# The last step's second layer in one run of 512 columns into two sums, its adds in another order, and other first transfers

## The chip, the cores and the metric

The kernel runs on one core of one Trainium2 chip. The metric is the device time of one execution in microseconds (us), as the median of several runs.

## The reference

An input x of 2 batches x 1024 tokens x 256 features goes through two layers, each added to its own input.

```python
# layer 0: gated experts beside a shared one, D = 256, H = 1024, four experts, two picked per batch
gate_logits = (gate_in @ gate_w + gate_b) * (1.0 + scale) + shift      # gate_in: means of x over tokens
topk_w, topk_i = jax.lax.top_k(softmax(gate_logits), 2)                # one choice for a whole batch
for e in range(4):
    h = gelu(x @ ew1[e] + eb1[e])
    out = out + w_be[:, e][:, None, None] * mask[e][None, :, None] * (h @ ew2[e] + eb2[e])
x = x + out + (gelu(x @ sw1 + sb1) @ sw2 + sb2)
# layer 1: the same numbers read as 256 x 1024, multiplied by a 256 x 256 matrix scaled by the batch's condition
w = weight * cond[:, None, :] / sqrt(256); w = w * rsqrt(sum(w * w, axis=2) + 1e-8)
x = x + einsum('boi,bil->bol', w, x.reshape(2, 256, 1024)).reshape(2, 1024, 256)
```

## The kernel before

Every float32 operand of a large product is split into a high part (fp32r, a cast) and a low part (the difference), and a product is three matmuls: high by high, high by low, low by high (`product`, L781 to L783). Features lie on the 128 partitions, tokens in the free dimension. The tokens are cut into four groups of 512, two to a batch.

The work runs in 12 steps of 8 chunks: 2 steps for each load of weights (the shared expert for both batches takes 4), one group of tokens each. In chunk n TensorE makes the first layer (`first`, six matmuls into a bank `hid`), ScalarE the gelu (L526), VectorE the high and low parts `h_hi` and `h_lo`, and three chunks later TensorE makes the second layer (`second`, into the banks `mlp`). Each engine's order is written out by hand: tables named `after` put side work behind the chunk (step, j). On ScalarE this is the high part of the next weights and inputs (`high_w1`, `high_w2`, `high_x`), on VectorE their low part.

At the start SP's queue issues the transfers of x, of the shared expert's weights in chunks (`w1_raw` five chunks 0 to 4, `w2_raw` two), and of the small inputs `sm`. TensorE makes seven warm-up matmuls on the identity matrix that GpSimd builds, and then `first_of_all`, the first layer of chunk 0.

The second reshape mixes tokens with features. For three of the four groups VectorE transposes blocks of 32 x 32 (`turn_squares`) into `turned`, `move_squares` writes them to DRAM (`squares`) and reads them back with four transfers into `rows` (for the last group's running sum: `last_sums`). ScalarE and VectorE split `rows` (`high_rows`, `low_rows`), TensorE multiplies by the scaled matrix (`conv`), and VectorE adds (`add_rows`). `conv(2)` and `low_rows(2)` are those of the group before the last one, the fourth trip to DRAM.

The last step (step 11) is different: its second layer (`second_last`) takes `h` as the stationary operand and the weights as the moving one, so that its result has tokens on partitions already. It adds up in half banks of 256 columns (`last_rows`), 32 products in all. `mix_last` is its product with the scaled matrix. VectorE first adds `last_sums` (L759), ScalarE takes the high part (L541), VectorE the low part (L765), and after `add_rows(2)` (L638) come the four last adds (L770), each followed by its store.

Of the kernel before, what the change touches and what calls it, by code (L numbers as in the profile page):

```python
# [70 lines left out]
H_RING, HID_RING, G_RING = 4, 4, 3  # L71
WARM_UPS = 7
LAG = 3
# [23 lines left out]
def build(nc, xt, w1s, w1e, w2s, w2e, b1e, small, mod_it, mod_oi, cond_rep, squares, out):  # L97
    with ExitStack() as ctx:
# [16 lines left out]
        w1_lo = sb("w1_lo", [P, 2, HC, DC, P], F32R)  # L115
        w2_hi = sb("w2_hi", [P, 2, HC, D], F32R)
        w2_lo = sb("w2_lo", [P, 2, HC, D], F32R)
        b1 = sb("b1", [P, LOADS, HC])
# [38 lines left out]
        rows = sb("rows", [P, QUARTERS, RUN])  # L157
        last_sums = sb("last_sums", [P, QUARTERS, RUN])
        turned = sb("turned", [P, QUARTERS, RUN])
        rows_hi = sb("rows_hi", [P, IC, HALF], F32R)  # L160
        rows_lo = sb("rows_lo", [P, IC, HALF], F32R)
        ident = sb("ident", [P, P])
        table_warm = sb("table_warm", [P, 1])
        ones = sb("ones", [B, P])
# [15 lines left out]
        dve_step = sem("dve_step")  # L180
        ident_ready = sem("ident_ready")
        consts_ready = sem("consts_ready")
        x_hi_ready = [sem(f"x_hi_ready{g}") for g in range(GROUPS)]
# [41 lines left out]
        last_hi_ready = sem("last_hi_ready")  # L225
        last_lo_ready = sem("last_lo_ready")
        last_rows_added = sem("last_rows_added")
        last_conv_ready = sem("last_conv_ready")
# [23 lines left out]
        def last_rows(r, ic):  # L252
            return (mlp[1] if r == 0 else hid[2:])[ic][:, 0:D]

        def last_conv(r, oc):
# [26 lines left out]
        def _(sp):  # L282
            for c in range(DC):
                sp.dma_start(acc[:, 0, c], xt[:, 0, c]).then_inc(x0_landed[c], 16)
            for k in (1, 2):
                a, z = W1_CHUNKS[k]
                sp.dma_start(w1_raw[:, a:z], w1s[:, a:z]).then_inc(sw1_landed[k], 16)
            sp.dma_start(sm[:], small).then_inc(small_landed, 16)
            sp.dma_start(w2_raw[:, 0:2], w2s[:, 0:2]).then_inc(sw2_landed[0], 16)
            for k in (3, 4):  # L290
                a, z = W1_CHUNKS[k]
                sp.dma_start(w1_raw[:, a:z], w1s[:, a:z]).then_inc(sw1_landed[k], 16)
            sp.dma_start(w2_raw[:, 2:8], w2s[:, 2:8]).then_inc(sw2_landed[1], 16)
            for g in range(1, GROUPS):
# [25 lines left out]
            def move_squares(m):  # L320
                to = last_sums if m == TURN_OF_LAST else rows
                sp.wait_ge(squares_turned, DC * (m + 1))
                sp.dma_start(squares[m], turned[:]).then_inc(squares_stored, 16)
                sp.wait_ge(squares_stored, 16 * (m + 1))
                for of in range(QUARTERS):
                    sp.dma_start(to[:, of], squares[m, SQ * of:SQ * (of + 1)].rearrange("a at f -> at a f")).then_inc(turn_landed, 16)  # L326

# [113 lines left out]
        def _(act):  # L441
            act.dma_start(w1_raw[:, 0:1], w1s[:, 0:1]).then_inc(sw1_landed[0], 16)
            act.wait_ge(ident_ready, 1)
            nc.scalar.activation(table_warm[:], ident[:, 0:1], ACT.Gelu_apprx_tanh)
# [52 lines left out]
            def scale_high(n):  # L497
                act.wait_ge(gelu_ready, n + 1)
                act.wait_ge(h_used, n - H_RING + 1)
                for s, _, _, i0, i1 in pieces(1):  # L500
# [7 lines left out]

            after = {(0, 0): [(high_w1, 3), (high_w2, 0)], (0, 1): [(high_w1, 4)], (0, 2): [(high_w2, 1)],
                     (0, 3): [(high_w2, 2)], (0, 4): [(high_x, 1)], (0, 5): [(high_w2, 3)],  # L510
# [37 lines left out]
        def _(dve):  # L548
# [152 lines left out]
            def scale_low(n):  # L701
# [6 lines left out]
                last.then_inc(h_ready, 1)  # L708

            v.memset(run_sum[:], 0.0).then_inc(dve_step, 1)  # L710
            chain[0] += 1
# [43 lines left out]
            for r in range(RH):  # L755
                dve.wait_ge(last_rows_ready[r], 1)
                for c in range(IC):
                    sums = last_sums[:].rearrange("p q (i r c b) -> p i r q c b", i=IC, r=RH, c=DC)[:, c, r]
                    v.tensor_tensor(last_sum[:, c, last_cols(r)].rearrange("p (c q b) -> p q c b", c=DC, q=QUARTERS),  # L759
                                    last_rows(r, c).rearrange("p (c q b) -> p q c b", c=DC, q=QUARTERS), sums,  # L760
                                    ALU.add).then_inc(last_rows_added, 1)
                for c in range(IC):
                    dve.wait_ge(last_rows_added, IC * r + c + 1)
                    dve.wait_ge(last_hi_ready, IC * r + c + 1)
                    v.tensor_tensor(last_lo[:, c, last_cols(r)], last_sum[:, c, last_cols(r)], last_hi[:, c, last_cols(r)],  # L765
                                    ALU.subtract).then_inc(last_lo_ready, 1)
# [8 lines left out]
        def _(pe):  # L775
            def warm_up(count):
                for _ in range(count):
                    nc.tensor.matmul(hid[0][:, 0:P], ident[:], ident[:], start=True, stop=True)  # L778

# [27 lines left out]
            def second_last(n, r):  # L807
# [8 lines left out]
                for i in range(IC):  # L816
                    at = slice(r * D + i * P, r * D + (i + 1) * P)
                    last = product(last_rows(r, i), h_hi[:, q, at], h_lo[:, q, at], w2_hi[:, w, j], w2_lo[:, w, j],
                                   j == 0, j == HC - 1)
                if j == HC - 1:  # L820
# [30 lines left out]
            EXPERT_LOADS = [(3, j) for j in (2, 3, 4, 5)]  # L851

            pe.wait_ge(ident_ready, 1)
            warm_up(WARM_UPS)


# [176 lines left out]
```

## Time and profile before

| | |
|---|---|
| median of 3 runs | 274.12 us (273.74 to 274.19) |
| the profiled execution | 273.65 us, its span 271.9 us |
| TensorE matmuls | 266.6 us busy, 98% of the span |
| TensorE weight loads | 227.1 us, 84% |
| VectorE | 184.8 us, 68% |
| ScalarE | 115.0 us, 42% |
| GpSimd | 21.6 us, 8% |

The span runs from the first to the last instruction of the program in the profile; the 1.75 us by which the execution is longer lie around it. The chain of work that ended last is 89% TensorE. Matmuls overlap in the records (a 512-column one is shown with 0.39 us and the next starts 0.23 us later), so their pace is read from their starts. The profile's row of slices gives the granted TensorE clock as full throughout.

### The profile page before, as it was taken

What the parts mean: (1) busy time and instruction counts of PE and PEld (TensorE: products, weight loads), DVE (VectorE), ACT (ScalarE), POOL (GpSimd) and SP (SyncE); (2) the same over time, 40 slices, a digit from 0 to 9 for tenths busy, and PEclk for the clock granted to TensorE, in tenths of its full rate; (3) what the DMA queues carried; (4) which work ended last, traced back from release to release, by engine and by line L of the source; (5) the groups of instructions that cost most, each with busy time, mean ns of one, the idle gap of its engine ahead of it and who ended that gap; (6) DMA issues with size and microseconds to landing.
All of it is one profiled execution on the core that took longest, in us unless ns stands there. A gap on an engine that the chain in (4) does not pass through costs nothing.

```text
span 271.9 us, 3824 instructions
## 1 busy us (share of the span) xinstructions
PE 266.6 (98%) x1292; PEld 227.1 (84%) x1292; DVE 184.8 (68%) x389; ACT 115.0 (42%) x211; POOL 21.6 (8%) x63
## 2 busy tenths in 40 slices
PE   7999999999999999999999999999999999999994
PEld 6788888788788888888888888889999988889984
DVE  3795879463698479856558658559989565639265
ACT  4753232222556564444444422247523341366630
POOL 2400000258700000000100000000000000000000
PEclk9999999999999999999999999999999999999999
DMA  6940000003404400340000421220021200131204
GB/s 184 382 172 2 0 1 0 2 0 127 185 2 154 157 0 22 139 155 2 2 2 2 155 112 47 93 68 2 2 77 66 76 21 2 78 135 55 96 31 154
DMA packets 8192, 20.17 MB, mean 74 GB/s; under 512 B 1376, under 2 KB 4192, under 8 KB 7136
## 3 DMA queue, kind: packets, MB, share of 16 engines
q1 hardware_dynamic: 7872, 19.46, 20.0%
q8 instruction: 23, 0.38, 0.6%
q10 hardware_dynamic: 288, 0.26, 0.3%
q14 instruction: 9, 0.07, 0.1%
HBM read 15.52 MB, written 4.19 MB: 73 GB/s over the span
## 4 chain that ended last, share of the span: by engine, by line
PE 89%; DVE 4%; DMA 3%; ACT 1%; issue 1%; SPq 1%; POOL 0%; DVEq 0%; POOLq 0%
PE hid L781 15%; PE mlp L781 14%; PE mlp L782 14%; PE mlp L783 14%; PE hid L783 14%; PE hid L782 14%; DMA rows<-squares_dram 2%; PE hid L778 1%; DMA squares_dram<-turned 1%; DVE acc L664 1%; DVE h_lo L705 1%; SPq L326 1%; DVE acc L638 1%; DVE turned L624 0%; DVE rows_lo L630 0%
## 5 line engine op out<-in xcount | busy, mean ns | idle before, releaser
L526 ACT ACTIVATE gelu<-hid,b 128x512 f32<-128x512 f32 x64 | 44.1, 690 | 93.7 <-PE hid L783 92.0
L742 DVE CAST h_hi<-gelu 128x512 fp32r<-128x512 f32 x88 | 37.5, 426 | 62.5 <-ACT gelu L526 62.1
L781 PE MATMUL hid<-x_hi,w_hi 128*128 128x512 f32 (+1 forms) x190 | 72.2, 380 | 0.0
L782 PE MATMUL hid<-x_lo,w_hi 128*128 128x512 f32 (+1 forms) x190 | 71.9, 378 | 0.0
L783 PE MATMUL hid<-x_hi,w_lo 128*128 128x512 f32 (+1 forms) x190 | 71.8, 378 | 0.0
L781 PE MATMUL mlp<-h_hi,w_hi 128*128 128x512 f32 (+1 forms) x176 | 66.4, 377 | 0.0
L783 PE MATMUL mlp<-h_hi,w_lo 128*128 128x512 f32 (+1 forms) x176 | 66.4, 377 | 0.0
L782 PE MATMUL mlp<-h_lo,w_hi 128*128 128x512 f32 (+1 forms) x176 | 66.3, 377 | 0.0
L744 DVE TENSOR_TENSOR h_lo<-gelu,h_hi 128x512 fp32r<-128x512 f32 x88 | 61.6, 700 | 3.0
L781 PEld LDWEIGHTS hid<-x_hi,w_hi 128*128 128x128 f32 x190 | 35.7, 188 | 6.5 <-DVE w_lo L671 0.4
L783 PEld LDWEIGHTS hid<-x_hi,w_lo 128*128 128x128 f32 x190 | 35.7, 188 | 6.3
L782 PEld LDWEIGHTS hid<-x_lo,w_hi 128*128 128x128 f32 x190 | 35.7, 188 | 6.0
L526 ACT ACTIVATE gelu<-hid,sm 128x512 f32<-128x512 f32 x32 | 22.0, 687 | 42.7 <-PE hid L783 42.3
L781 PEld LDWEIGHTS mlp<-h_hi,w_hi 128*128 128x128 f32 x176 | 33.0, 188 | 5.8 <-DVE w_lo L676 0.2
L783 PEld LDWEIGHTS mlp<-h_hi,w_lo 128*128 128x128 f32 x176 | 33.0, 188 | 5.7
L782 PEld LDWEIGHTS mlp<-h_lo,w_hi 128*128 128x128 f32 x176 | 33.0, 188 | 5.6
L664 DVE SCALAR_TENSOR_TENSOR acc<-mlp,coef,acc 128x170 f32<-128x170 f32 (+2 forms) x58 | 15.9, 337 | 0.0
L705 DVE SCALAR_TENSOR_TENSOR h_lo<-gelu,coef,h_hi 128x170 fp32r<-128x170 f32 (+1 forms) x24 | 8.0, 390 | 10.1 <-ACT h_hi L502 10.1
L696 DVE TENSOR_TENSOR w_lo<-w_raw,w_hi 128x512 fp32r<-128x512 f32 x16 | 11.8, 736 | 0.1
L488 ACT ACTIVATE w_hi<-w_raw 128x512 fp32r<-128x512 f32 x16 | 10.0, 623 | 4.3 <-DMA w_raw<-in_w1e_dram 4.3
L476 ACT ACTIVATE acc<-acc,bias 128x170 f32<-128x170 f32 (+2 forms) x32 | 10.9, 391 | 0.0
L698 DVE TENSOR_TENSOR w_lo<-w_raw,w_hi 128x512 fp32r<-128x512 f32 x16 | 10.9, 684 | 0.0
(139 smaller groups left out, 196.1 us busy)
## 6 DMA issues: line engine op xcount, KB each, us to landing
w_raw<-in_w1e_dram SPq DMA_DIRECT2D x4, 1024.0 KB, 4.8
w_raw<-in_w2e_dram SPq DMA_DIRECT2D x4, 1024.0 KB, 4.9
squares_dram<-turned SPq DMA_DIRECT2D x4, 512.0 KB, 2.6
acc<-in_xt_dram SPq DMA_DIRECT2D x3, 512.0 KB, 9.4
rows<-squares_dram SPq DMA_DIRECT2D x12, 128.0 KB
out_dram<-acc SPq DMA_DIRECT2D x6, 256.0 KB, 2.1
w_raw<-in_w1s_dram SPq DMA_DIRECT2D x3, 256.0 KB, 5.6
w_raw<-in_w2s_dram SPq DMA_DIRECT2D x1, 768.0 KB, 7.8
```

The lines of the kernel that those rows point to most:

```text
L476: last = nc.scalar.activation(to, to, ACT.Identity, bias=bias[:, c, b, s:s + 1])
L488: last = nc.scalar.activation(w1_hi[:, u, q], w1_raw[:, q], ACT.Copy)
L526: nc.scalar.activation(gelu[:, n % G_RING], hid_bank(n)[:], ACT.Gelu_apprx_tanh, bias=by).then_inc(gelu_ready, 1)
L664: last = v.scalar_tensor_tensor(out=to, in0=of, scalar=coef[:, b, k:k + 1], in1=to, op0=ALU.mult, op1=ALU.add)
L696: v.tensor_tensor(w1_lo[:, u, q], w1_raw[:, q], w1_hi[:, u, q], ALU.subtract).then_inc(w1_ready, 1)
L698: v.tensor_tensor(w2_lo[:, u, q], w2_raw[:, q], w2_hi[:, u, q], ALU.subtract).then_inc(w2_ready, 1)
L705: last = v.scalar_tensor_tensor(out=of_block(h_lo[:, n % H_RING], i0, i1), in0=of_block(gelu[:, n % G_RING], i0, i1), scalar=coef[:, B - 1 ...
L742: v.tensor_copy(h_hi[:, n % H_RING], gelu[:, n % G_RING]).then_inc(h_hi_ready, 1)
L744: v.tensor_tensor(h_lo[:, n % H_RING], gelu[:, n % G_RING], h_hi[:, n % H_RING], ALU.subtract).then_inc(h_ready, 1)
L781: nc.tensor.matmul(to, s_hi, m_hi, start=first, stop=False)
L782: nc.tensor.matmul(to, s_hi, m_lo, start=False, stop=False)
L783: return nc.tensor.matmul(to, s_lo, m_hi, start=False, stop=final)
```

## The change

It has four parts, beside a wider layout of `w2_hi` and `w2_lo` (one buffer `w2_both`, in which the two lie side by side for each chunk).

1. `second_last`: the matmuls high by high and high by low become one of 512 columns, into the two halves of a bank; low by high stays, into the first half. The second half is a sum of its own, and VectorE adds the two halves and `last_sums` in two adds (`last_part`).
2. The last adds: VectorE adds for both r first, and takes the four low parts after them.
3. The read-back from DRAM is still four transfers of 128 KB, each now for 32 partitions with four runs of 1 KB, in place of 128 partitions with one run.
4. The start: the warm-ups (eight now) read a buffer that VectorE sets; `sm` is issued from ScalarE's queue; SP waits for earlier landings before it issues the w1 chunks 3 and 4 and the rest of w2; ScalarE's `after` table is shifted.

```diff
@@ start of SP's queue
-            sp.dma_start(sm[:], small).then_inc(small_landed, 16)
             sp.dma_start(w2_raw[:, 0:2], w2s[:, 0:2]).then_inc(sw2_landed[0], 16)
+
             for k in (3, 4):
                 a, z = W1_CHUNKS[k]
+                sp.wait_ge(sw1_landed[k - 2], 16)
                 sp.dma_start(w1_raw[:, a:z], w1s[:, a:z]).then_inc(sw1_landed[k], 16)
+            sp.wait_ge(sw2_landed[0], 16)
             sp.dma_start(w2_raw[:, 2:8], w2s[:, 2:8]).then_inc(sw2_landed[1], 16)
@@ move_squares
-                for of in range(QUARTERS):
-                    sp.dma_start(to[:, of], squares[m, SQ * of:SQ * (of + 1)].rearrange("a at f -> at a f")).then_inc(turn_landed, 16)
+                for at in range(QUARTERS):
+                    sp.dma_start(to[SQ * at:SQ * (at + 1)],
+                                 squares[m, :, at].rearrange("(of a) f -> a of f", of=QUARTERS)).then_inc(turn_landed, 16)
@@ ScalarE
             act.dma_start(w1_raw[:, 0:1], w1s[:, 0:1]).then_inc(sw1_landed[0], 16)
+            act.dma_start(sm[:], small).then_inc(small_landed, 16)
...
-            after = {(0, 0): [(high_w1, 3), (high_w2, 0)], (0, 1): [(high_w1, 4)], (0, 2): [(high_w2, 1)],
+            after = {(0, 0): [(high_w2, 0)], (0, 1): [(high_w1, 3)], (0, 2): [(high_w1, 4), (high_w2, 1)],
@@ VectorE
+            v.memset(warm[:], 1.0).then_inc(warm_ready, 1)
             v.memset(run_sum[:], 0.0).then_inc(dve_step, 1)
...
                 for c in range(IC):
                     sums = last_sums[:].rearrange("p q (i r c b) -> p i r q c b", i=IC, r=RH, c=DC)[:, c, r]
-                    v.tensor_tensor(last_sum[:, c, last_cols(r)].rearrange("p (c q b) -> p q c b", c=DC, q=QUARTERS),
-                                    last_rows(r, c).rearrange("p (c q b) -> p q c b", c=DC, q=QUARTERS), sums,
+                    v.tensor_tensor(last_part[:, r, c].rearrange("p (c q b) -> p q c b", c=DC, q=QUARTERS),
+                                    last_rows_lo(r, c).rearrange("p (c q b) -> p q c b", c=DC, q=QUARTERS), sums,
+                                    ALU.add).then_inc(last_part_added, 1)
+                for c in range(IC):
+                    dve.wait_ge(last_part_added, IC * r + c + 1)
+                    v.tensor_tensor(last_sum[:, c, last_cols(r)], last_rows(r, c), last_part[:, r, c],
                                     ALU.add).then_inc(last_rows_added, 1)
+            for r in range(RH):
                 for c in range(IC):
                     dve.wait_ge(last_rows_added, IC * r + c + 1)
@@ TensorE
-                    nc.tensor.matmul(hid[0][:, 0:P], ident[:], ident[:], start=True, stop=True)
+                    nc.tensor.matmul(hid[0][:, 0:P], warm[:], warm[:], start=True, stop=True)
...
-                    last = product(last_rows(r, i), h_hi[:, q, at], h_lo[:, q, at], w2_hi[:, w, j], w2_lo[:, w, j],
-                                   j == 0, j == HC - 1)
+
+                    if j < HC - 1:
+                        nc.tensor.matmul(last_rows_both(r, i), h_hi[:, q, at], w2_both[:, w, j].rearrange("p s d -> p (s d)"),
+                                         start=(j == 0), stop=False)
+                    last = nc.tensor.matmul(last_rows(r, i), h_lo[:, q, at], w2_hi[:, w, j], start=False, stop=False)
+                    if j == HC - 1:
+                        last = nc.tensor.matmul(last_rows_both(r, i), h_hi[:, q, at],
+                                                w2_both[:, w, j].rearrange("p s d -> p (s d)"), start=False, stop=True)
...
+            pe.wait_ge(warm_ready, 1)
+            warm_up(WARM_UPS)
             pe.wait_ge(ident_ready, 1)
-            warm_up(WARM_UPS)
```

On TensorE, at the end of `second_last` (names: out<-moving operand, stationary operand, width of the result), there stood before, for the last chunk (from its second product on):

```order
L781 MATMUL mlp<-w_hi,h_hi 128x256
L782 MATMUL mlp<-w_lo,h_hi 128x256
L783 MATMUL mlp<-w_hi,h_lo 128x256
L781 MATMUL hid<-w_hi,h_hi 128x256 [waits h_ready]
L782 MATMUL hid<-w_lo,h_hi 128x256
L783 MATMUL hid<-w_hi,h_lo 128x256
L781 MATMUL hid<-w_hi,h_hi 128x256
L782 MATMUL hid<-w_lo,h_hi 128x256
L783 MATMUL hid<-w_hi,h_lo 128x256
L781 MATMUL mlp<-rows_hi,mod_hi 128x512 [waits rows_ready,acc_ready,mod_ready]
```

and there stands now:

```order
L842 MATMUL mlp<-w_both,h_lo 128x256 [waits h_ready]
L844 MATMUL mlp<-w_both,h_hi 128x512
L842 MATMUL mlp<-w_both,h_lo 128x256
L844 MATMUL mlp<-w_both,h_hi 128x512
L842 MATMUL hid<-w_both,h_lo 128x256 [waits h_ready]
L844 MATMUL hid<-w_both,h_hi 128x512
L842 MATMUL hid<-w_both,h_lo 128x256
L844 MATMUL hid<-w_both,h_hi 128x512
L801 MATMUL mlp<-rows_hi,mod_hi 128x512 [waits rows_ready,acc_ready,mod_ready]
```

Of the three matmuls of a product two are left, with the same number of columns, and `conv(2)`, the 512-column matmul on `rows_hi`, follows as before. In the chunks ahead of the last one the 512-column matmul comes first.

On VectorE, behind `low_rows(2)`, there stood before:

```order
L630 TENSOR_TENSOR rows_lo<-rows,rows_hi 128x512 [waits rows_hi_ready] x2
L759 TENSOR_TENSOR turned<-mlp,last_sums 128x4x2x32 [waits last_rows_ready0,turn_landed]
L759 TENSOR_TENSOR turned<-mlp,last_sums 128x4x2x32
L765 TENSOR_TENSOR x_lo<-turned,x_hi 128x256 [waits last_hi_ready,last_rows_added] x2
L759 TENSOR_TENSOR turned<-hid,last_sums 128x4x2x32 [waits last_rows_ready1]
L759 TENSOR_TENSOR turned<-hid,last_sums 128x4x2x32
L765 TENSOR_TENSOR x_lo<-turned,x_hi 128x256 [waits last_hi_ready,last_rows_added] x2
L638 SCALAR_TENSOR_TENSOR acc<-mlp,norm,rows 128x512 [waits conv_ready,norm_ready]
```

and there stands now:

```order
L644 TENSOR_TENSOR rows_lo<-rows,rows_hi 128x512 [waits rows_hi_ready] x2
L774 TENSOR_TENSOR last_part<-mlp,last_sums 128x4x2x32 [waits last_rows_ready0,turn_landed]
L774 TENSOR_TENSOR last_part<-mlp,last_sums 128x4x2x32
L779 TENSOR_TENSOR turned<-mlp,last_part 128x256 [waits last_part_added] x2
L774 TENSOR_TENSOR last_part<-hid,last_sums 128x4x2x32 [waits last_rows_ready1]
L774 TENSOR_TENSOR last_part<-hid,last_sums 128x4x2x32
L779 TENSOR_TENSOR turned<-hid,last_part 128x256 [waits last_part_added] x2
L785 TENSOR_TENSOR x_lo<-turned,x_hi 128x256 [waits last_hi_ready,last_rows_added] x4
L652 SCALAR_TENSOR_TENSOR acc<-mlp,norm,rows 128x512 [waits conv_ready,norm_ready]
```

Four adds of 256 columns are new, and the low parts of r = 0, which stood ahead of the wait for r = 1, stand behind it.

On ScalarE, from the end of the first inputs' high parts on, there stood before (`sw2_landed0` is the first part of w2, `sw1_landed3` and `sw1_landed4` the w1 chunks 3 and 4):

```order
L526 ACTIVATE gelu<-hid,sm 128x512 [waits small_landed,hidden_ready]
L457 ACTIVATE w_hi<-w_raw 128x512 [waits sw1_landed3]
L462 ACTIVATE w_hi<-w_raw 128x512 [waits sw2_landed0]
L526 ACTIVATE gelu<-hid,sm 128x512 [waits hidden_ready]
L457 ACTIVATE w_hi<-w_raw 128x512 [waits sw1_landed4]
L526 ACTIVATE gelu<-hid,sm 128x512 [waits hidden_ready]
L462 ACTIVATE w_hi<-w_raw 128x512 [waits sw2_landed1]
```

and there stands now:

```order
L540 ACTIVATE gelu<-hid,sm 128x512 [waits small_landed,hidden_ready]
L476 ACTIVATE w_both<-w_raw 128x2x256 [waits sw2_landed0]
L540 ACTIVATE gelu<-hid,sm 128x512 [waits hidden_ready]
L471 ACTIVATE w_hi<-w_raw 128x512 [waits sw1_landed3]
L540 ACTIVATE gelu<-hid,sm 128x512 [waits hidden_ready]
L471 ACTIVATE w_hi<-w_raw 128x512 [waits sw1_landed4]
L476 ACTIVATE w_both<-w_raw 128x2x256 [waits sw2_landed1]
```

The high part of w2's first chunk has moved ahead of that of w1 chunk 3, and the second gelu now waits for neither of w1's chunks 3 and 4.

## Rows read from the trace of the kernel before

**Rows 1.** The page: the span, and TensorE's busy time with its share.

```profile
span 271.9 us, 3824 instructions
...
PE 266.6 (98%) x1292; PEld 227.1 (84%) x1292; DVE 184.8 (68%) x389; ACT 115.0 (42%) x211; POOL 21.6 (8%) x63
```

**Rows 2.** Timeline of VectorE and TensorE, first 7.5 us: start, duration, instruction, releaser.

```profile
0.81 0.09 DVE L710 MEMSET run_sum<- 128x36 f32 x1 [0.81 <-PEq L1018]
...
6.29 0.42 DVE L671 TENSOR_TENSOR w_lo<-w_raw,w_hi 128x256 fp32r<-128x256 f32 x1
...
1.52 3.36 PE L778 MATMUL hid<-ident 128*128 128x128 f32 x14 [1.52 <-POOL ident L358]
...
5.81 0.63 PE L894 MATMUL hid<-x_hi,w_hi 128*128 128x512 f32 x1
6.24 0.52 PE L896 MATMUL hid<-x_hi,w_lo 128*128 128x512 f32 x1
6.59 0.63 PE L899 MATMUL hid<-x_lo,w_hi 128*128 128x512 f32 x2
7.05 0.40 PE L781 MATMUL hid<-x_hi,w_hi 128*128 128x512 f32 x1
```

**Rows 3.** Timeline of ScalarE, VectorE and TensorE, 9 to 13.6 us.

```profile
9.18 0.63 ACT L457 ACTIVATE w_hi<-w_raw 128x512 fp32r<-128x512 f32 x1 [1.24 <-DMA w_raw<-in_w1s_dram]
...
10.37 0.70 DVE L676 TENSOR_TENSOR w_lo<-w_raw,w_hi 128x512 fp32r<-128x512 f32 x1 [1.16 <-ACT w_hi L462]
...
12.05 0.68 DVE L671 TENSOR_TENSOR w_lo<-w_raw,w_hi 128x512 fp32r<-128x512 f32 x1
...
10.71 0.39 PE L782 MATMUL hid<-x_lo,w_hi 128*128 128x512 f32 x1
...
13.59 0.40 PE L781 MATMUL hid<-x_hi,w_hi 128*128 128x512 f32 x1
```

**Rows 4.** Transfers issued between 3.0 and 3.5 us: count, KB, us to landing.

```profile
w_raw<-in_w2s_dram SPq DMA_DIRECT2D x1, 256.0 KB, 5.4
```

**Rows 5.** Timeline of TensorE: its pace, and the start of `conv(2)`.

```profile
25.16 0.39 PE L781 MATMUL mlp<-h_hi,w_hi 128*128 128x512 f32 x1
...
256.36 0.28 PE L781 MATMUL mlp<-w_hi,h_hi 128*128 128x256 f32 x1
...
261.99 0.28 PE L783 MATMUL hid<-w_hi,h_lo 128*128 128x256 f32 x1
262.49 0.47 PE L781 MATMUL mlp<-rows_hi,mod_hi 128*128 128x512 f32 x1 [0.22 <-DVE rows_lo L630]
```

**Rows 6.** The last read-back in the chain that ended last: start, duration, what.

```profile
254.46 6.51 DMA rows<-squares_dram
```

**Rows 7.** Stretches: length, busy (count) PE, PEld, DVE, ACT, POOL; clock, DMA share, GB/s.

```profile
254.40:260.50 6.10, 6.10 (x48) 5.84 (x47) 2.02 (x6) 2.91 (x8) 0.00 (x0) 1.00 0.25 85
...
267.70:270.50 2.80, 0.67 (x6) 0.46 (x4) 1.43 (x4) 0.00 (x0) 0.00 (x0) 1.00 0.99 345
```

**Rows 8.** Stores issued in the last 6 us: count, KB each, us to landing.

```profile
out_dram<-acc SPq DMA_DIRECT2D x3, 128.0 KB, 2.2
```

**Rows 9.** Timeline of ScalarE and VectorE from 257 us to the end.

```profile
257.28 1.10 ACT L502 ACTIVATE h_hi<-gelu,coef 128x170 fp32r<-128x170 f32 x3
...
258.41 1.01 DVE L705 SCALAR_TENSOR_TENSOR h_lo<-gelu,coef,h_hi 128x170 fp32r<-128x170 f32 x3 [1.81 <-ACT h_hi L502]
261.65 1.29 DVE L630 TENSOR_TENSOR rows_lo<-rows,rows_hi 128x512 fp32r<-128x512 f32 x2 [2.23 <-ACT rows_hi L467]
262.86 0.75 DVE L759 TENSOR_TENSOR turned<-mlp,last_sums 128x256 f32<-128x256 f32 x2
263.83 0.76 DVE L765 TENSOR_TENSOR x_lo<-turned,x_hi 128x256 fp32r<-128x256 f32 x2 [0.22 <-ACT x_hi L541]
...
266.16 1.40 DVE L638 SCALAR_TENSOR_TENSOR acc<-mlp,norm,rows 128x512 f32<-128x512 f32 x2
...
268.26 0.87 DVE L770 SCALAR_TENSOR_TENSOR acc<-mlp,norm,turned 128x256 f32<-128x256 f32 x2
```

More of the change, by code:

```diff
@@ L71 @@
 H_RING, HID_RING, G_RING = 4, 4, 3
-WARM_UPS = 7
+WARM_UPS = 8
 LAG = 3
@@ L115, in build @@
         w1_lo = sb("w1_lo", [P, 2, HC, DC, P], F32R)
-        w2_hi = sb("w2_hi", [P, 2, HC, D], F32R)
-        w2_lo = sb("w2_lo", [P, 2, HC, D], F32R)
+        w2_both = sb("w2_both", [P, 2, HC, 2, D], F32R)
+        w2_hi, w2_lo = w2_both[:, :, :, 0], w2_both[:, :, :, 1]
         b1 = sb("b1", [P, LOADS, HC])
@@ L158, in build @@
         last_sums = sb("last_sums", [P, QUARTERS, RUN])
+        last_part = sb("last_part", [P, RH, IC, D])
         turned = sb("turned", [P, QUARTERS, RUN])
@@ L162, in build @@
         ident = sb("ident", [P, P])
+        warm = sb("warm", [P, P])
         table_warm = sb("table_warm", [P, 1])
@@ L181, in build @@
         ident_ready = sem("ident_ready")
+        warm_ready = sem("warm_ready")
         consts_ready = sem("consts_ready")
@@ L226, in build @@
         last_lo_ready = sem("last_lo_ready")
+        last_part_added = sem("last_part_added")
         last_rows_added = sem("last_rows_added")
@@ L253, in last_rows, with last_rows_both, last_rows_lo @@
             return (mlp[1] if r == 0 else hid[2:])[ic][:, 0:D]
+        def last_rows_both(r, ic):
+            return (mlp[1] if r == 0 else hid[2:])[ic][:]
+        def last_rows_lo(r, ic):
+            return last_rows_both(r, ic)[:, D:]
         def last_conv(r, oc):
```

## The prediction

> **What bounds the kernel now.** I read the page first, then the paces on TensorE, then the two ends. TensorE is busy for 98% of the 271.9 us [rows 1], so the middle is a gapless stream and only three things can move the end: the time before the stream is dense, the number and length of its matmuls, and what follows its last one. Pace, from starts: 51 steps of 512 columns lie between 13.59 and 25.16, 0.227 us each [rows 3, 5]; 47 steps of 256 columns between 256.36 and 261.99, 0.120 us each [rows 5].
>
> At the start, the warm-ups wait 1.52 us for GpSimd's identity matrix and run 3.36 us, to 4.88. The first real streams are slow: 5.81 to 6.24 is 0.43 us for 512 columns, the 1.2 GHz level; the next takes 0.35, and from 6.59 on the pace is 0.23, the 2.4 GHz level [rows 2]. Then from the start at 10.71 to that at 13.59 there are 11 steps, which take 2.88 us in place of 2.52 at the pace of 7.05 to 10.71 (16 steps in 3.66) [rows 2, 3]: 0.35 us lost. Their cause is ScalarE's queue: w1 chunk 3 was waited for until 9.18, behind it stood w2's first chunk and the second gelu, so VectorE's low parts of w2 (10.37, after 1.16 idle) and of w1 chunk 3 (12.05 to 12.73) came late [rows 3].
>
> At the end, `second_last` issues its last matmul at 261.99, and `conv(2)` starts at 262.49 instead of 262.11, for it waits for `rows_lo` [rows 5]. That one goes back through VectorE (261.65) [rows 9] to the read-back, which landed 6.51 us after 254.46, at 260.97 [rows 6]. Meanwhile the DMA share is 0.25 at 85 GB/s, as of four engines of sixteen, against 0.99 in the final stores [rows 7]. ScalarE had been free since 258.38, VectorE since 259.42 [rows 9]. From 261.65 VectorE works nearly without a pause to 269.13: it, not TensorE, sets the end [rows 9].
>
> **The change, part by part.**
>
> *Start, order and landings: -0.35.* w2's first part lands at 3.07 + 5.4 = 8.5 at the latest [rows 4], so its high part can be made at 8.5 to 9.2, the second gelu at 9.2 to 9.9, and w1 chunk 3 follows at 9.9 to 10.5 even if it lands as late as 9.18 [rows 3]. VectorE then has low w2 by 9.9, h by 11.0, low w1 chunk 3 by 11.7, before TensorE asks at 12.5. Chunk 4, which the second gelu no longer precedes, is asked for at 18, the rest of w2 at about 17. SP's three new waits hold back issues by 1.5 to 3.5 us, but the two transfers in flight keep the engines fed for most of that; the inputs of the next groups are needed after 20 us. If the queue does run dry, 3 us of slack absorb it. So both small stalls go: 0.35, bounds 0 and 0.36.
>
> *Warm-ups: -0.2.* VectorE is at work at 0.81 [rows 2]; setting 128 x 128 numbers there takes no more than some 0.2 us, so the warm-ups begin near 1.05, 0.45 earlier. Eight take 3.36 x 8 / 7 = 3.8 us and end at 4.9, as now. If the clock rises 0.45 earlier too, about half of that is won on streams at half pace, 0.22; VectorE's low w1 chunk 1, done at 6.71 [rows 2], limits it to 0.3. If its moment is not tied to the first matmul, nothing is won in a given run. I take 0.2, bounds 0 and 0.3.
>
> *`sm` from ScalarE's queue: +0.05.* 37 KB now travel beside the first x. Bounds 0 and 0.2.
>
> *Merged matmuls.* A product takes 3 x 0.120 = 0.360 now; 0.227 + 0.120 = 0.347 then; 32 products save 0.43. Lower bound 0 (the per-matmul part stays). `second_last` then ends its stream at 261.69 instead of 262.11.
>
> The Trainium skill's page "TensorE: Matmul & The Clock Gate" ("Back-to-back issue gap") gives N / 2.4 + 2.5 ns for an isolated matmul, 109 ns for 256 columns; by it a merge would save only 2.5 ns, 0.08 us for 32. The trace shows 120 and 227, so about 13 ns for each matmul beside its columns [rows 3, 5], and the sum goes by those.
>
> *Read-back.* Nothing in the trace shows a transfer to 32 partitions. Bounds for the landing: as now, 260.97; or as the 128 KB stores, 2.2 us after issue [rows 8], that is 256.7. I take the latter, as the same bytes in the same runs of 1 KB, with 32 in place of 4 as the outermost count of the source, should spread as others do. The page "DMA: Bandwidth & Descriptors" ("Why a DMA increments its semaphore by 16 and not by 1") says that the number of engines is the largest up to 16 that divides the outermost counts of both sides: 4 before, 16 now.
>
> *The tail: -0.7.* With rows there by 258.4, ScalarE makes `rows_hi` at 258.4 to 259.55 and VectorE `rows_lo` at 259.45 to 260.75, all under TensorE's stream. `conv(2)` starts at 261.69, 0.80 earlier, and needs 2.88 us (262.49 to 265.37), `mix_last` 2.84: the last result at about 267.7. VectorE can start its adds when r = 0 is complete, about 261.2. Eight adds instead of four, at 0.35 each (0.75 for two that overlap) [rows 9], end at 264.05; that is 4 x 0.35 = 1.4 more work on the engine that sets the end, and what pays for it is the 2.1 us (260.75 against 262.86) by which it can be free earlier. Four low parts at 0.34: 265.4; no wait for ScalarE between them, as its high parts lag by one step only. `add_rows(2)` 1.35: 266.8; four last adds 1.65: 268.45, against 269.13. Gain 0.68. `mix_last` would start at 264.57, and its first low part is there at 264.4, its second at 264.75 (asked for at 264.9): no stall, but the margin is 0.1. The final stores shift along. Bounds: without the merge gain 0.3; with every add at 0.30 0.9.
>
> Sum: -0.35 - 0.2 + 0.05 - 0.7 = -1.2. The profiled execution is 273.65 us, so 272.45; the median of the runs is 0.47 higher, and the change should shift it alike: 272.9.
>
> **The rivals.**
> - *Forecast as above:* 272.9, own range 272.5 to 273.3. Chance 0.60.
> - *The read-back stays slow (32 partitions as target).* Then VectorE starts `rows_lo` at 261.65 as now, and the four extra adds stand on the path: 262.94 + 8 x 0.35 + 4 x 0.34 + 1.35 + 1.65 = 270.1, 1.0 later than 269.13; less 0.5 at the start: 274.6. It decides from a landing after 259.2, since low rows end 2.0 after a landing (260.97 to 262.94) and are wanted at 261.2; at 260.4 the whole 1.2 is gone. For it: nothing shows this shape. Against: 0.25 of 16 engines is what a split over the count of 4 gives. Chance 0.08.
> - *The merge saves nothing* (the weight load, or two writes to one bank, costs the 13 ns): `last_rows_ready` 0.4 later, tail -0.3, total -0.85: 273.3. Against: the 13 ns are the same at 256 and 512 columns. Chance 0.12.
> - *The waits on SP's queue starve the start*, or `sm` delays x: the 0.5 of the start is lost and up to 0.5 more: 273.4 to 273.9. For: the engines are kept full now only because everything is issued at once. Against: ScalarE, not the DMA engines, made TensorE wait. Chance 0.13.
> - *More at the start* (x and w1 land sooner, the clock rises at once): 272.4. Chance 0.07.
>
> **How the numbers follow.** A difference of 0.2% (0.55 us) is about what can be told from none: faster is below 273.57. The forecast, the merge rival and the last one are faster; of the starved start half is same, a little slower. Faster 0.80, same 0.11, slower 0.09. Likeliest 272.9. The range takes in the rivals but the slow read-back and the worst of the starved start: 272.3 to 273.7.
>
> **What would show it.** Read-back landing near 256.7 with a DMA share well over 0.25; no idle before `conv(2)`; a step from 512 to 256 and back of 0.347; VectorE's new adds 0.35 apart and starting near 261; 11 steps after 10.7 us in 2.5; warm-ups from 1.05. Wrong if `rows_hi` waits for a DMA after 258.4, if `mix_last` waits for low parts, or if a gelu before 20 us waits for a landing.

## The result, and the profile after

The changed kernel takes 272.79 us as the median of 6 runs (272.26 to 272.96), against 274.14 us (273.74 to 274.2) of the kernel before on the same chip: the ratio is 0.9957, with a 95% interval of 0.9946 to 0.9967. Forecast were 272.9 us and a range of 272.3 to 273.7. The profiled execution took 272.69 us, its span is 270.9 us, 0.96 us less than the 271.86 of before.

The trace after divides this well. From the gelu of chunk 8 to that of chunk 88 (the first of the last step) ScalarE takes 211.76 us in the trace of before, of after, and of each of the ten kernels below. The stretch takes the same time in all twelve, so all differences lie in front of it or behind it. The rows are the gelu of chunk 88, before and after:

```profile
237.12 0.69 ACT L526 ACTIVATE gelu<-hid,b 128x512 f32<-128x512 f32 x1 [2.03 <-PE hid L783]
```

```profile
236.74 0.69 ACT L540 ACTIVATE gelu<-hid,b 128x512 f32<-128x512 f32 x1 [2.03 <-PE hid L803]
```

At that gelu the changed kernel is 0.38 us ahead. The last add ended 32.01 us after it before and 31.28 after, 0.73 less; the end of the span comes 2.74 us behind the last add before and 2.88 after, 0.14 more.

**The start after.** TensorE's timeline, answering to [rows 2, 3]:

```profile
1.05 3.79 PE L798 MATMUL hid<-warm 128*128 128x128 f32 x16 [1.05 <-DVE warm L724]
4.68 0.77 PE L921 MATMUL hid<-x_hi,w_hi 128*128 128x512 f32 x1
5.25 0.63 PE L923 MATMUL hid<-x_hi,w_lo 128*128 128x512 f32 x1
...
6.19 0.42 PE L923 MATMUL hid<-x_hi,w_lo 128*128 128x512 f32 x1
6.45 0.63 PE L926 MATMUL hid<-x_lo,w_hi 128*128 128x512 f32 x2
6.92 0.40 PE L801 MATMUL hid<-x_hi,w_hi 128*128 128x512 f32 x1
...
8.32 0.50 PE L801 MATMUL hid<-x_hi,w_hi 128*128 128x512 f32 x1
8.66 0.39 PE L802 MATMUL hid<-x_lo,w_hi 128*128 128x512 f32 x1
...
12.31 0.39 PE L803 MATMUL mlp<-h_hi,w_both 128*128 128x512 f32 x1
12.54 0.39 PE L801 MATMUL hid<-x_hi,w_hi 128*128 128x512 f32 x1
```

The warm-ups begin 0.47 earlier, the pace of 2.4 GHz stands from the start at 6.45, against 6.59 before, and the late step between 12.4 and 12.8 is gone (0.23 from 12.31 to 12.54). But a new one is there: 8.32 to 8.66 is 0.34 for 512 columns, 0.11 late. This is the first matmul of the third chunk, which waits for w1 chunk 2. Two rows of the transfer that brings it, issued near 2.1 us (count, KB, us to landing), before and after, show that it came later, at 6.9 in place of 6.2:

```profile
w_raw<-in_w1s_dram SPq DMA_DIRECT2D x1, 256.0 KB, 4.1
```

```profile
w_raw<-in_w1s_dram SPq DMA_DIRECT2D x1, 256.0 KB, 4.8
```

The granted clock doesn't tell the two levels apart here. In this stretch of the trace of before (columns as in [rows 7]) it reads 1.00, while a step of 512 columns takes 0.43 us [rows 2]; the levels are read from the steps.

```profile
5.00:6.00 1.00, 1.00 (x3) 0.82 (x4) 1.00 (x3) 0.33 (x1) 0.00 (x0) 1.00 0.98 184
```

**The end after.** Timeline of ScalarE, VectorE and TensorE, answering to [rows 5, 9]:

```profile
256.77 1.09 ACT L516 ACTIVATE h_hi<-gelu,coef 128x170 fp32r<-128x170 f32 x3
257.77 1.13 ACT L481 ACTIVATE rows_hi<-rows 128x512 fp32r<-128x512 f32 x2
...
258.82 1.29 DVE L644 TENSOR_TENSOR rows_lo<-rows,rows_hi 128x512 fp32r<-128x512 f32 x2
261.05 0.76 DVE L774 TENSOR_TENSOR last_part<-mlp,last_sums 128x256 f32<-128x256 f32 x2 [0.94 <-PE mlp L844]
...
263.71 1.42 DVE L785 TENSOR_TENSOR x_lo<-turned,x_hi 128x256 fp32r<-128x256 f32 x4
265.05 1.40 DVE L652 SCALAR_TENSOR_TENSOR acc<-mlp,norm,rows 128x512 f32<-128x512 f32 x2
266.37 0.87 DVE L790 SCALAR_TENSOR_TENSOR acc<-hid,norm,turned 128x256 f32<-128x256 f32 x2
267.15 0.87 DVE L790 SCALAR_TENSOR_TENSOR acc<-mlp,norm,turned 128x256 f32<-128x256 f32 x2
...
255.84 0.39 PE L840 MATMUL mlp<-w_both,h_hi 128*128 128x512 f32 x1
256.07 0.28 PE L842 MATMUL mlp<-w_both,h_lo 128*128 128x256 f32 x1
...
260.08 0.28 PE L842 MATMUL mlp<-w_both,h_lo 128*128 128x256 f32 x1
...
261.48 0.39 PE L801 MATMUL mlp<-rows_hi,mod_hi 128*128 128x512 f32 x1
```

`rows_hi` waits for no DMA, `conv(2)` follows with no idle time 1.01 earlier than before, and VectorE works from 261.05 to 268.02 without a pause. It still sets the end. Twelve products lie between 255.84 and 260.08, 0.353 us each; before, the twelve that began at 256.36 took 0.359. The read-back's last transfer was issued at 253.72 and landed at 256.80; the row of all twelve read-backs into `rows` (KB each, median us to landing) and the stretch with most of it (columns as in [rows 7]):

```profile
rows<-squares_dram SPq DMA_DIRECT2D x12, 128.0 KB, 2.9
```

```profile
254.40:256.40 2.00, 2.00 (x11) 1.68 (x10) 1.01 (x3) 1.03 (x4) 0.00 (x0) 1.00 0.55 156
```

### The profile page after: what moved, and what is told of

Same layout as the page of the kernel before. It is cut to its first block, busy times and chain, and to the rows that moved or that the text cites. A ratio compares the mean times of both kernels' runs of the same rounds, so it can differ in the third digit from the quotient of the medians.

```text
span 270.9 us, 3769 instructions
## 1 busy us (share of the span) xinstructions
PE 266.2 (98%) x1262; PEld 225.5 (83%) x1262; DVE 185.8 (69%) x394; ACT 114.7 (42%) x211; POOL 22.5 (8%) x63
## 4 chain that ended last, share of the span: by engine, by line
PE 96%; DVE 2%; issue 0%; DVEq 0%
PE hid L801 15%; PE hid L803 15%; PE hid L802 15%; PE mlp L801 15%; PE mlp L803 15%; PE mlp L802 15%; PE hid L798 1%; PE hid L840 1%; PE mlp L840 1%; PE mlp L842 1%; PE hid L842 1%; DVE last_part L774 1%; DVE acc L652 0%; DVE acc L790 0%; DVE turned L779 0%; PE hid L921 0%
## 5 line engine op out<-in xcount | busy, mean ns | idle before, releaser
L757 DVE CAST h_hi<-gelu 128x512 fp32r<-128x512 f32 x88 | 38.3, 435 | 60.5 <-ACT gelu L540 60.2
L803 PE MATMUL mlp<-h_hi,w_both 128*128 128x512 f32 (+1 forms) x176 | 66.4, 377 | 0.0
L801 PE MATMUL mlp<-h_hi,w_both 128*128 128x512 f32 (+1 forms) x176 | 66.4, 377 | 0.0
L802 PE MATMUL mlp<-h_lo,w_both 128*128 128x512 f32 (+1 forms) x176 | 66.3, 377 | 0.0
L803 PEld LDWEIGHTS mlp<-h_hi,w_both 128*128 128x128 f32 x176 | 33.0, 188 | 5.7
L802 PEld LDWEIGHTS mlp<-h_lo,w_both 128*128 128x128 f32 x176 | 33.0, 188 | 5.7
L801 PEld LDWEIGHTS mlp<-h_hi,w_both 128*128 128x128 f32 x176 | 33.0, 188 | 5.6
L710 DVE TENSOR_TENSOR w_lo<-w_raw,w_hi 128x512 fp32r<-128x512 f32 x16 | 11.0, 684 | 0.1
L712 DVE TENSOR_TENSOR w_both<-w_raw,w_both 128x512 fp32r<-128x512 f32 x16 | 10.9, 684 | 0.0
```

The lines of the kernel that those rows point to most:

```text
L710: v.tensor_tensor(w1_lo[:, u, q], w1_raw[:, q], w1_hi[:, u, q], ALU.subtract).then_inc(w1_ready, 1)
L712: v.tensor_tensor(w2_lo[:, u, q], w2_raw[:, q], w2_hi[:, u, q], ALU.subtract).then_inc(w2_ready, 1)
L757: v.tensor_copy(h_hi[:, n % H_RING], gelu[:, n % G_RING]).then_inc(h_hi_ready, 1)
L801: nc.tensor.matmul(to, s_hi, m_hi, start=first, stop=False)
L802: nc.tensor.matmul(to, s_hi, m_lo, start=False, stop=False)
L803: return nc.tensor.matmul(to, s_lo, m_hi, start=False, stop=final)
```

## The experiments

Each kernel is the changed one with the edit shown, unless another is named. Ratios are to the kernel before on the same chip. The last three columns come from the one profiled run of each kernel: "last add" is its end counted from the gelu of chunk 88, and "end" that of the span; "start" is the gelu of chunk 8, counted from the start of the span. The medians come from four sets of runs, each with the kernel before beside it, which has 274.14 ("changed"), 273.93 (the four kernels from "three matmuls" to "r = 0 first"), 273.98 ("changed, again", "no waits on SP", "old transfers" and "old warm-ups") and 274.28 (the other two). So medians are compared within a set, and ratios across them.

| kernel | median, us | ratio (95%) | start | last add | end |
|---|---|---|---|---|---|
| before | 273.93 to 274.28 | 1 | 25.36 | 32.01 | 34.75 |
| changed | 272.79 | 0.9957 (0.9946 to 0.9967) | 24.98 | 31.28 | 34.16 |
| changed, again | 272.85 | 0.9963 (0.9947 to 0.9978) | 24.62 | 31.28 | 34.25 |
| three matmuls | 272.34 | 0.9940 (0.9923 to 0.9956) | 25.11 | 31.33 | 33.66 |
| old read-back | 274.26 | 1.0018 (1.0003 to 1.0032) | 24.99 | 32.92 | 35.72 |
| before, new read-back alone | 272.87 | 0.9966 (0.9953 to 0.9979) | 25.05 | 31.33 | 33.68 |
| r = 0 first | 272.08 | 0.9931 (0.9915 to 0.9947) | 25.13 | 31.07 | 33.44 |
| no waits on SP | 273.71 | 0.9990 (0.9965 to 1.0015) | 27.06 | 31.28 | 34.19 |
| old transfers | 273.34 | 0.9983 (0.9969 to 0.9997) | 25.20 | 31.28 | 34.09 |
| old warm-ups | 272.84 | 0.9957 (0.9941 to 0.9973) | 24.73 | 31.27 | 34.05 |
| old order on ScalarE | 273.20 | 0.9961 (0.9948 to 0.9974) | 25.36 | 31.28 | 34.26 |
| r = 0 first, w2 waits | 272.12 | 0.9925 (0.9904 to 0.9946) | 24.65 | 31.07 | 33.46 |

The theory was that of the prediction: the early read-back pays in the tail, where VectorE sets the end. Its rival was that the merged matmuls pay. For the start the theory was that ScalarE's order made the late step, the rival that SP's new waits are what helps.

**Three matmuls again.** The merge undone, with four adds; VectorE's part of the edit is left out here.

```diff
-                        nc.tensor.matmul(last_rows_both(r, i), h_hi[:, q, at], w2_both[:, w, j].rearrange("p s d -> p (s d)"), ...)
...
-                    last = nc.tensor.matmul(last_rows(r, i), h_lo[:, q, at], w2_hi[:, w, j], start=False, stop=False)
+                    last = product(last_rows(r, i), h_hi[:, q, at], h_lo[:, q, at], w2_hi[:, w, j], w2_lo[:, w, j], j == 0, j == HC - 1)
```

> The changed kernel with the merge alone undone: three matmuls of 256 columns for each product again, and four adds in place of eight. Theory (the early read-back pays in the tail, and VectorE sets the end there; the merge gives TensorE 0.2 us and VectorE's four more adds take it back): conv(2) starts about 0.2 us later than the 261.48 of the changed kernel, VectorE then has idle time before its last adds, TensorE sets the end, last add ends near 268.0 as in the changed kernel, span 270.9 within 0.15, and no difference in the median. Rival (the merge is what pays): span longer by 0.4 us or more, 271.3.

The last add is at 31.33, 0.05 behind the changed kernel's, where no difference was expected. What I had not expected is that the end is 0.5 us earlier (33.66 against 34.05 to 34.26 in the six traces with the changed kernel's tail), and the median with it, by the ratios: 0.9940 against 0.9957 and 0.9963, though the intervals overlap. Timeline of VectorE and SP's queue in this kernel:

```profile
264.08 1.54 DVE L652 SCALAR_TENSOR_TENSOR acc<-mlp,norm,rows 128x512 f32<-128x512 f32 x2
265.59 0.48 DVE L786 SCALAR_TENSOR_TENSOR acc<-hid,norm,turned 128x256 f32<-128x256 f32 x1
...
267.71 0.48 DVE L786 SCALAR_TENSOR_TENSOR acc<-mlp,norm,turned 128x256 f32<-128x256 f32 x1 [0.22 <-PE mlp L799]
...
264.86 1.15 SPq L345 DMA_DIRECT2D out_dram<-acc  x2
```

and of SP's queue in the changed kernel:

```profile
265.82 1.30 SPq L345 DMA_DIRECT2D out_dram<-acc  x2
267.17 1.43 SPq L356 DMA_DIRECT2D out_dram<-acc  x3
```

VectorE is now ahead of TensorE and waits for it. So `add_rows(2)` ends, and its two stores of 256 KB leave, 1 us earlier, ahead of the last store. In the changed kernel 1 MB of stores goes out in a heap. DMA share and GB/s of the second behind each last add (268.5 to 269.5), in the changed kernel and in this one:

```profile
268.50:269.50 1.00, 0.00 (x0) 0.00 (x0) 0.00 (x0) 0.00 (x0) 0.00 (x0) 1.00 1.05 345
```

```profile
268.50:269.50 1.00, 0.00 (x0) 0.00 (x0) 0.00 (x0) 0.00 (x0) 0.00 (x0) 1.00 0.64 216
```

The transfer that lands last took 2.3 us from its issue in the changed kernel (SP's third small store, issued at 268.15) and 1.9 in this one (ScalarE's store, issued at 268.23):

```profile
out_dram<-acc SPq DMA_DIRECT2D x1, 128.0 KB, 2.3
```

```profile
out_dram<-acc ACTq DMA_DIRECT2D x1, 128.0 KB, 1.9
```

In the changed kernel the last to land is not the store of the last add. SP's third small store belongs to the third add, which ended at 267.63; it was issued 0.5 later, as SP's issues come 0.48 to 0.50 apart and the adds 0.39. The merge with its four adds brings 0.05 us to the last add and costs 0.5 behind it. That this is the stores' crowding is read from these rows; no run changed the stores alone.

**The old read-back.**

```diff
-                for at in range(QUARTERS):
-                    sp.dma_start(to[SQ * at:SQ * (at + 1)],
-                                 squares[m, :, at].rearrange("(of a) f -> a of f", of=QUARTERS)).then_inc(turn_landed, 16)
+                for of in range(QUARTERS):
+                    sp.dma_start(to[:, of], squares[m, SQ * of:SQ * (of + 1)].rearrange("a at f -> at a f")).then_inc(turn_landed, 16)
```

> The changed kernel with the read-back for 128 partitions with one run of 1 KB each, as before. Theory: the read-back lands 6.5 us after its last issue near 254.1, at 260.6; rows_lo starts at 261.3, and all eight adds stand behind it: last add ends near 269.6 in place of 268.0, span 272.5, 1.5 us longer, so slower than the kernel before in the tail. Rival (TensorE sets the end, the read-back costs only the wait before conv(2)): 0.4 us longer, span 271.3.

Span 272.46, last add at 32.92: 1.64 us behind the changed kernel's. VectorE's timeline has the eight adds behind the wait:

```profile
261.49 1.29 DVE L643 TENSOR_TENSOR rows_lo<-rows,rows_hi 128x512 fp32r<-128x512 f32 x2 [2.58 <-ACT rows_hi L480]
262.70 0.75 DVE L773 TENSOR_TENSOR last_part<-mlp,last_sums 128x256 f32<-128x256 f32 x2
```

The theory holds (span 272.5 and last add near 269.6 expected, 269.66 measured), and the kernel is slower than before, by 0.33 us, even with the new start: the four extra adds stand on the path as soon as the read-back is late.

**The new read-back alone,** in the kernel before.

> The kernel before with the new read-back alone. Theory: conv(2) starts at 262.11 in place of 262.49, VectorE's four adds and four low parts have slack, last add ends near 268.5 in place of 269.1, span 271.3 in place of 271.9, so 0.6 us faster than before. Rival (the merge is what pays): 0.2 us or nothing.

VectorE's timeline has `rows_lo` early and the last add waiting for TensorE:

```profile
259.03 1.29 DVE L631 TENSOR_TENSOR rows_lo<-rows,rows_hi 128x512 fp32r<-128x512 f32 x2
267.65 0.48 DVE L771 SCALAR_TENSOR_TENSOR acc<-mlp,norm,turned 128x256 f32<-128x256 f32 x1 [0.22 <-PE mlp L784]
```

The last add is 0.68 earlier than before, nearly all of the 0.73 of the whole change; the end is 1.07 earlier, since here too the stores spread. More than the whole tail's gain (0.59) comes from this one edit, and the other tail edits give 0.5 of it back.

The median is 1.06 us below that of before, where 0.6 was expected, and the ratio, 0.9966, can't be told from the changed kernel's 0.9957 and 0.9963: the other three parts together bring nothing that these runs can tell. Three matmuls, beside it on the same chip, divides them. The two kernels have the same tail (last add 31.33 in both, end 33.66 and 33.68) and differ in the start, and the one with the new start is 0.53 us faster by the medians (272.34 against 272.87; the intervals just touch). So the new start is worth about 0.5 us, and the merge with its adds about takes it back.

**r = 0 first.** The order of the last chunks in `second_last`.

```diff
-            for r in range(RH):
-                for n in range(N_LAST - LAG, N_LAST):
-                    second_last(n, r)
-            for r in range(RH):
-                second_last(N_LAST, r)
+            for n, r in [(N_LAST - 3, 0), (N_LAST - 2, 0), (N_LAST - 1, 0), (N_LAST - 3, 1), (N_LAST - 2, 1),
+                         (N_LAST, 0), (N_LAST - 1, 1), (N_LAST, 1)]:
+                second_last(n, r)
```

> The changed kernel with r = 0 of the last chunk made before the last two chunks of r = 1. Theory: VectorE, which sets the end, gets r = 0 complete 0.7 us sooner (260.35 in place of 261.05) with no later r = 1, TensorE's stream is as long as now; last add is then set by TensorE's last matmul (267.01 plus 0.3) and ends near 267.75 in place of 268.02: 0.27 us faster, span 270.6. Rival (TensorE sets the end already): no change, span 270.9.

VectorE's first and last adds in its timeline:

```profile
260.50 0.76 DVE L774 TENSOR_TENSOR last_part<-mlp,last_sums 128x256 f32<-128x256 f32 x2 [0.24 <-PE mlp L844]
...
267.48 0.48 DVE L790 SCALAR_TENSOR_TENSOR acc<-mlp,norm,turned 128x256 f32<-128x256 f32 x1 [0.23 <-PE mlp L803]
```

The last add comes 0.21 earlier (0.27 expected) and now waits for TensorE, and the end 0.72 earlier, again by the stores. With this order the merge brings its 0.2 us: end 33.44 against 33.66 with three matmuls in the old order. Three matmuls in the new order were not run; in the old one their last add already waits for TensorE.

**The changed kernel again,** on the chip of the kernels without SP's waits, with the old transfers and with the old warm-ups.

> The changed kernel again, on the chip of the three runs beside it. Both theories: 1.1 to 1.4 us faster than the kernel before, and in the profile 34.16 us from the gelu of the last step's first chunk to the end of the span, since what follows that gelu repeats within 0.02 us from run to run.

End at 34.25, expected 34.16; the last add agrees to the hundredth, so the stores behind it vary by 0.1. The ratio is 0.9963: 1.13 us faster than before.

**No waits on SP.**

```diff
-                sp.wait_ge(sw1_landed[k - 2], 16)
...
-            sp.wait_ge(sw2_landed[0], 16)
```

> The changed kernel without SP's three waits for earlier landings; sm still comes from ScalarE's queue and ScalarE's order is the new one. Theory (ScalarE's order removed the stall near 12.8 us, the waits do nothing for TensorE): TensorE has no late step between 10.7 and 13.6 us, w1 chunk 4 is there by 10.5 instead of 11.7, the time is that of the changed kernel within 0.15 us. Rival (all transfers at once make the first ones late, and the waits are what helps): w2's first part and w1 chunk 2 land later and the kernel is 0.3 us slower.

The result is on the rival's side: the median is 0.86 us above that of the changed kernel beside it, with runs from 272.75 to 276.34 against 272.42 to 273.65, though the intervals of the two ratios overlap. The profiled run is one of the long ones, 274.80, 1.1 us above its own median. The landing of w1 chunk 2, and TensorE's waits, in this trace:

```profile
w_raw<-in_w1s_dram SPq DMA_DIRECT2D x1, 256.0 KB, 6.8
```

```profile
PE hid L799 <- DVE w_lo L683: 1.7, 1, 1.7
```

The chunk was issued at 2.12, as always, but landed at 8.9, in the changed kernel's two traces at 6.9 and 6.3. That what is issued behind it while it is in flight can hold it up fits this. One trace doesn't show it: in three others with everything issued at once it landed at 6.2, 6.4 and 7.1.

**The old transfers and the old order on ScalarE,** and **the old order on ScalarE alone.** The edit of the order is shown; the first kernel has the old transfers too (`sm` from SP's queue, no waits there).

```diff
-            after = {(0, 0): [(high_w2, 0)], (0, 1): [(high_w1, 3)], (0, 2): [(high_w1, 4), (high_w2, 1)],
+            after = {(0, 0): [(high_w1, 3), (high_w2, 0)], (0, 1): [(high_w1, 4)], (0, 2): [(high_w2, 1)],
```

> The changed kernel with the first transfers and ScalarE's order as before: sm from SP's queue, no waits there, w1 chunk 3 ahead of w2's first chunk. The new warm-ups stay. Theory: the late steps at 11.2 and 12.4 to 12.8 us return and cost 0.35 us, 0.3 to 0.4 slower than the changed kernel. Rival (the start's gain is that of the clock alone): no difference.

> The changed kernel with ScalarE's old order (w1 chunk 3 ahead of w2's first chunk, chunk 4 ahead of the third gelu), SP's waits kept. Theory of the prediction (ScalarE's order alone made the late step near 12.8 us): it comes back and costs 0.3 us, as much as undoing the transfers too (0.5). Rival (SP's waits carry the whole gain of the start): no difference from the changed kernel.

With both undone the median is 0.49 us above that of the changed kernel beside it (the intervals overlap here too). In its profiled run chunk 2 landed at 7.09, and TensorE lost 0.33 at 7.98 and 0.11 at 8.55:

```profile
7.98 0.39 PE L801 MATMUL hid<-x_hi,w_lo 128*128 128x512 f32 x1
8.55 0.50 PE L799 MATMUL hid<-x_hi,w_hi 128*128 128x512 f32 x1 [0.17 <-DVE w_lo L683]
8.88 0.39 PE L800 MATMUL hid<-x_lo,w_hi 128*128 128x512 f32 x1
```

No late step follows at 12.4, where one was expected; it may be the same delay, paid at one place or at the other. With the order alone undone the late step is back, in this timeline (0.37 and 0.33 in place of 0.23):

```profile
12.42 0.39 PE L803 MATMUL mlp<-h_hi,w_both 128*128 128x512 f32 x1
12.79 0.50 PE L801 MATMUL hid<-x_hi,w_hi 128*128 128x512 f32 x1
13.12 0.39 PE L802 MATMUL hid<-x_lo,w_hi 128*128 128x512 f32 x1
```

but the ratio, 0.9961, is that of the changed kernel (0.9957, 0.9963). So the order is worth about 0.25 in a trace and nothing that these medians can tell. As far as they tell, the transfers carry the start's gain, SP's waits above all.

**The old warm-ups,** seven on the identity matrix from 1.52 us.

> The changed kernel with the warm-ups as before: seven, on the identity matrix, from 1.52 us. Theory: TensorE's pace doubles later by up to 0.45 us in most runs, so the median is about 0.2 us slower and the runs spread over more than a microsecond, as those of the kernel before and of the kernel with the new read-back alone do, against 0.4 to 0.7 with the early warm-ups. Rival (the moment does not follow the first matmul): no difference in median or spread.

No difference is seen: the ratio is 0.9957, and the median that of the changed kernel beside it, 272.84 against 272.85. The runs spread over 0.7 us, those of the changed kernel over 1.2, so the part of the theory on the spread fell. A gain of 0.2 us is too small for these runs to rule out.

**w2's first part waits too,** with r = 0 first.

```diff
+            sp.wait_ge(sw1_landed[1], 16)
             sp.dma_start(w2_raw[:, 0:2], w2s[:, 0:2]).then_inc(sw2_landed[0], 16)
```

> The kernel with r = 0 first, and w2's first part issued only when w1 chunk 1 has landed. Theory (what is in flight behind w1 chunk 2 delays it, and TensorE's third chunk hangs on it): chunk 2 lands by 6.2 us in place of 6.3 to 6.9, w2's first part by 8.7, in time for its use near 11 us; median 0 to 0.3 us faster than the kernel with r = 0 first alone, 1.9 to 2.1 faster than before, and runs within 0.3 us of each other. Rival (w2 comes too late): TensorE waits for its low part at 11 us and the kernel is 0.3 slower.

Chunk 2 landed at 6.03, the earliest of all, w2 at 8.19, and TensorE waited for neither. The row of chunk 2:

```profile
w_raw<-in_w1s_dram SPq DMA_DIRECT2D x1, 256.0 KB, 3.9
```

The profiled span is the shortest, 269.87. The runs lie within 0.73 us, where 0.3 was expected. The ratio, 0.9925, can't be told from the 0.9931 of r = 0 first, but by the ratios both are 0.7 to 1.0 us better than the changed kernel.

## Why the prediction was right, and where its steps were not

The time (272.9, measured 272.79) and the direction hold, and so does the main mechanism, the early read-back. But four steps of the sum were off, and that the time agrees to 0.1 us is partly luck. The sum was made for the profiled execution, 272.45 from 273.65; that took 272.69, a gain of 0.96 and not 1.2 (0.38 at the start, 0.59 in the tail). The median was put 0.47 above it, as before, and lies 0.10 above it. The two misses nearly cancel, and beside the kernel before on another chip the gain is 1.13 us, not 1.35.

- *Tail, -0.7.* To the last add it is -0.73. Counted with the start's 0.38, VectorE began its adds 0.2 late (261.05; forecast 261.2 before the start's gain), as the merge saved less; the adds are 0.33 apart and not 0.35, which made it good, and the end of VectorE is at 268.02 (268.45 less the start's 0.38 is 268.07). The read-back's landing, 256.80, meets the 256.7 forecast by luck: it took 3.1 us from the last issue, not the 2.2 of the stores, but that issue came at 253.72 and not at 254.46. It had 1 us to spare.
- *"The final stores shift along"* failed. They cost 0.14 more than before, and 0.5 more than in a kernel whose VectorE has slack. The row with a DMA share of 0.99 in the last 2.8 us [rows 7] was read only as a proof that stores use all engines. It fits as well that the last store stands behind 1 MB.
- *Merged matmuls, 0.43 for 32 products.* Measured 0.006 a product, 0.2 for 32. The term used the pace of 0.227 from a stretch of 512-column matmuls alone; in the merged stretch a 512-column one takes 0.227 to 0.241 by the starts, 0.236 on average, and a 256-column one 0.117. The bound of 0 for the merge was as near as the forecast. And since VectorE sets the end, TensorE's 0.2 is worth nothing without another order.
- *Order and landings, -0.35.* The late step went and the profiled start is 0.38 ahead, and the two kernels with the same tail put the whole start at 0.53 by the medians, near the 0.5 forecast for it. But the cause was only half seen. The waits were counted as a risk; the run without them is 0.86 us slower by the medians, and the one with the old order alone isn't slower by the ratio. In the trace of before chunk 2 happened to land early, at 6.2, and what that landing can cost in other runs did not show. The rival that the waits starve the start had the sign wrong.
- *Warm-ups, -0.2.* Nothing in the medians, which can't tell 0.2 from none. In twelve traces the first stream at full pace begins between 5.1 and 6.9 us. Among those with warm-ups from 1.05 us it begins as early as 5.12 and as late as 6.90, among those from 1.52 at 5.25, 6.14 and 6.59: the 0.47 us doesn't show beside that. So the lower bound, that the moment isn't tied to the first matmul, is the nearer. The Trainium skill's page "TensorE: Matmul & The Clock Gate" ("What's actually happening") says that the point of transition varies from run to run, as it depends on a phase that the kernel's start doesn't reset. These traces agree in that it varies, by 1.8 us.
- *`sm` from ScalarE's queue, +0.05.* x's first half landed at 3.85 to 4.29, before 4.02: too small to tell.

The rule on engines for a DMA (the Trainium skill, "DMA: Bandwidth & Descriptors", "Why a DMA increments its semaphore by 16 and not by 1") held. Before, the read-back stood at a DMA share of 0.25 for 6.1 us and landed at 260.97 [rows 6, 7]; after, its four transfers, issued from 252.40 to 253.72, landed at 254.99, 255.70, 256.18 and 256.80. Its rival, a slow transfer to 32 partitions, is out. The other rule, N / 2.4 + 2.5 ns for an isolated matmul (the Trainium skill, "TensorE: Matmul & The Clock Gate", "Back-to-back issue gap"), would have the merge save 0.08 us. In this stream the trace has 113 to 120 ns at 256 columns and 226 to 241 at 512, and the merge saved 0.2.

What stays open is whether and by how much w1 chunk 2 is held up by the transfers issued behind it, and why a 512-column matmul takes 0.236 in the merged stretch and 0.227 in the middle of the kernel.

## What to carry to other kernels

Work taken from a saturated engine and given to another pays only if that one has slack at that very place; look at the last microseconds engine by engine, the stores' queue included, before a matmul is traded for adds. The outermost count of both sides of a DMA is worth a look wherever the DMA share stands at a simple fraction such as 0.25. At the start, waits that hold later loads back are worth a try where the next chunk hangs on an early landing. Measure them over many runs, since a single trace of the start is one draw. And undo each part of a change by itself: here one of the four brought nearly all that the whole did.

## What the runs showed of the hardware that was not expected

- The landing of one early transfer varied by 2.9 us. The same 256 KB issued at 2.12 us took 3.9 us with nothing behind it until 5.1, 4.1 to 4.9 with one transfer right behind it and the next from 5.2, and 4.1, 4.3, 5.0 and 6.8 in the four traces with all of them behind it (before, the new read-back alone, the old transfers, no waits on SP). The ranges overlap, so these traces alone don't show that the queue behind it is the cause.
- Stores at the end: the span ended 2.33 to 2.38 us after the last add in the four traces where the stores before it were spread, and 2.74 to 2.98 in the eight where they were not. The store that landed last took 1.9 us from its issue in the four and 2.3 in the eight.
- From the gelu of chunk 8 to that of chunk 88 twelve traces agree to 0.01 us in 211.76. What varies from run to run is the first 13 us, and by 0.2 us the stores at the end.
